# Moments, roots and scales of the last stage made for pairs of steps, rows finished three steps behind

**Profile.** One profiled execution on the slowest core, in us unless ns is written; L12 is line 12 of the kernel. 1 busy time (PEld: TensorE's weight loads), 2 busy tenths in 40 slices (PEclk: granted clock), 3 DMA queues, 4 the chain that ended last, 5 costly groups with the idle time before them and its releaser, 6 DMA issues.

```text
span 1326.3 us, 25677 instructions
## 1 busy us (share of the span) xinstructions
PE 1118.9 (84%) x6654; PEld 891.3 (67%) x6760; DVE 1020.1 (77%) x4022; ACT 841.2 (63%) x3439; POOL 819.4 (62%) x836
## 2 busy tenths in 40 slices
PE   2999999998999999998688778999549999999910
PEld 2888888887888888887566666777326555555500
DVE  5667777778888888887698889777788888888820
ACT  0665555566777777777467667888427777777720
POOL 5766666666555555550666656766006777677766
PEclk9999999999999999999799999999769999999965
DMA  3677677765666666665465556666418878888631
GB/s 84 181 218 214 211 213 212 217 207 190 223 225 224 223 224 224 223 223 207 140 182 177 182 168 182 189 193 190 143 32 266 267 265 264 269 265 264 205 113 41
DMA packets 161092, 263.16 MB, mean 198 GB/s; under 512 B 31293, under 2 KB 50155, under 8 KB 160947
## 3 DMA queue, kind: packets, MB, share of 16 engines
q1 hardware_dynamic: 131250, 222.47, 51.0%
q0 software_dynamic: 29696, 39.05, 11.9%
HBM read 143.79 MB, written 130.26 MB: 207 GB/s over the span
## 4 chain that ended last, share of the span: by engine, by line
PE 41%; POOL 18%; DVE 12%; issue 10%; ACT 9%; DMA 9%; SPq 1%; DVEq 0%; POOLq 0%; ACTq 0%
POOL out L659 16%; PE bank L730 13%; DMA heads_all<-src_cols 4%; DMA y_e<-src_cols 4%; PE bank L757 3%; PE bank L756 3%; PE bank L838 3%; ACT squares L958 3%; ACT squares_e L958 3%; PE bank L736 3%; PE bank L715 3%; PE bank L727 3%; PE bank L821 3%; PE bank L822 2%; DVE out_st L1263 2%
## 5 line engine op out<-in xcount | busy, mean ns | idle before, releaser
L730 PE MATMUL bank<-w_yz,x_t 128*128 128x256 f32 x1568 | 404.6, 381 | 8.8 <-DVE out_st L1263 5.2
L958 ACT ACTIVATE squares<-bank 128x256 bf16<-128x256 f32 (+1 forms) x784 | 291.7, 379 | 121.3 <-PE bank L730 121.2
L730 PEld LDWEIGHTS bank<-w_yz,x_t 128*128 128x128 f32 x1568 | 298.7, 191 | 55.5 <-issue 0.6
L659 POOL DMA_INDIRECT out<-rows,dst_inner x196 | 217.5, 1109 | 110.6 <-issue 66.3
L629 POOL DMA_INDIRECT ring<-y_rows,q_i x196 | 196.2, 1001 | 135.9 <-DMA ring<-src_rows 82.9
L588 POOL DMA_INDIRECT ring<-in_x,heads_all x196 | 185.9, 949 | 129.5 <-PE bank L736 84.4
L588 POOL DMA_INDIRECT ring<-in_x,src_i x196 | 185.3, 945 | 90.8 <-issue 52.5
L1263 DVE TENSOR_TENSOR out_st<-bank,s_z 128x256 f32<-128x256 f32 x392 | 166.2, 424 | 13.4
L958 ACT ACTIVATION_READ_ACCUMULATOR squares<-bank 128x1 f32 (+1 forms) x784 | 157.9, 201 | 0.0
L1258 DVE RECIPROCAL s_z<-root_z 128x2 f32<-128x2 f32 x392 | 63.3, 161 | 95.4 <-ACT root_z L973 91.4
L1242 DVE COPY x_t<-bank 128x512 f32<-128x512 f32 x148 | 101.4, 685 | 36.9 <-PE bank L715 36.9
(11 more groups left out here) (285 smaller groups left out, 2282.4 us busy)
## 6 DMA issues: line engine op xcount, KB each, us to landing
x_in<-in_x SPq DMA_DIRECT2D x195, 256.0 KB
out<-out_st SPq DMA_DIRECT2D x195, 256.0 KB, 2.1
src_rows<-delta SPq DMA_DIRECT2D x49, 256.0 KB
y_rows<-y_e SPq DMA_DIRECT2D x49, 256.0 KB, 2.6
node_rows<-node SPq DMA_DIRECT2D x49, 256.0 KB
h_rows<-delta SPq DMA_DIRECT2D x49, 256.0 KB, 2.4
ring<-src_rows SPq DMA_DIRECT2D x49, 256.0 KB, 4.1
ring<-node_rows SPq DMA_DIRECT2D x49, 256.0 KB, 4.1
```

Source lines behind the costliest of these rows:

```text
L659: pool.indirect_dma_start(out[:, :], bass.IndirectOffsetOnAxis(ap=dst_inner[0:EARLY, t:t + 1], axis=0), rows[0:EARLY, t, :], None, bounds_ ...
L730: mm = pe.matmul(bank[0:parts, b, j * 256:j * 256 + 256], x_t[:, k % 2, r:r + parts], w_yz[:, :], start=False, stop=True, skip_group_check ...
L958: return nc.scalar.activation(squares_to, in_, ACT.Square, scale=float(D) ** -0.5, accum_out=out1)
```

**Old kernel.**

| | us |
|---|---|
| runs, median (lowest to highest of 3) | 1330.23 (1329.49 to 1331.12) |
| the profiled execution's own time | 1328.07 |
| span of the profile, first to last instruction | 1326.3 |
| mean granted TensorE clock, share of full speed | 0.955 |

**Reference program.**

```python
# layer 0: messages of both ends, summed over the edges of a destination, then a linear update
messages = concat([x[src], x[dst]]) @ W_msg + b_msg
agg = segment_sum(messages, dst)
x = layernorm(x + concat([x, agg]) @ W_upd + b_upd)
# layer 1: attention over edges and one self loop for each of the 100000 nodes, 4 heads of 32 columns
h = (x @ W.T).reshape(n, 4, 32)
alpha = leaky_relu(a_src[src] + a_dst[dst], 0.2)      # a_src, a_dst: h times the attention vectors
e = exp(alpha - segment_max(alpha, dst)[dst]); e = e / segment_sum(e, dst)[dst]
out = segment_sum(h[src] * (e + 1.0), dst)
x = layernorm(x + out)                                # layernorm: (x - mean) / sqrt(var + 1e-5)
```

**Change tried.** Three things change in stage D. The moments, the root and the scales are made for two steps at once, an even one and the odd one after it, by operations of eight columns in place of four: `moments_of` and `root` in the even steps, `scales` in the odd ones (steps 0 and 1 and the last, 48, stay alone). `finish` runs three steps behind in place of two. The store of the last 18 partitions' rows, `store_late`, runs four steps behind in place of three. The temporary tiles are made for two steps. `norms` waits for the moments that read its half of `bn6`, in place of the scales.

```diff
--- before.py
+++ after.py
@@ -179,7 +179,7 @@
         x1_t = sb("x1_t", [P, ST * D])
 
         bn6 = sb("bn6", [P, 2, ST, 6])
-        cv_sum, m_diff, m_sq = sb("cv_sum", [P, ST]), sb("m_diff", [P, ST]), sb("m_sq", [P, ST])
+        cv_sum, m_diff, m_sq = sb("cv_sum", [P, 2, ST]), sb("m_diff", [P, 2, ST]), sb("m_sq", [P, 2, ST])
         mv = sb("mv", [P, 2, ST, 2])
         root_o = sb("root_o", [P, 2, ST])
         rstd = sb("rstd", [P, 2, ST])
@@ -301,6 +301,18 @@
             for v in range(NV):
                 step(v, v // 4, v % 4, d_group(v), d_prior(v))
 
+        def batch(v):
+
+            return v if v < 2 else 1 + v // 2
+
+        def steps_of(b):
+
+            return range(b, b + 1) if b < 2 else range(2 * b - 2, min(2 * b, NV))
+
+        def halves_of(b):
+
+            return slice(steps_of(b)[0] % 2, steps_of(b)[-1] % 2 + 1)
+
         def is_end(v):
             return isinstance(v, int) and v == NV - 1
 
@@ -530,8 +542,8 @@
                     load_x(ahead(g))
                 if v + 3 < NV:
                     load_d(v + 3)
-                if v >= 3:
-                    store_late(v - 3)
+                if v >= 4:
+                    store_late(v - 4)
                 if done is not None:
                     store_out(done)
 
@@ -548,7 +560,7 @@
 
             over_d_steps(step_d)
             store_sums(NV - 1)
-            for v in range(NV - 3, NV):
+            for v in range(NV - 4, NV):
                 store_late(v)
             load_late()
 
@@ -1077,15 +1089,15 @@
                 dst4 = x_t[:, k % 2, :].rearrange("p (j r) -> p j r", j=J)[:, :, 0:parts]
                 nc.scalar.copy(dst4, src4).then_inc(xt_ready, 1)
 
-            def root(v, s):
-                act.wait_ge(mv_made, v + 1)
-
-                atleast(act, rstd_made, v - 1)
-                nc.scalar.activation(root_o[:, s % 2, :], mv[:, s % 2, :, 1], ACT.Sqrt, bias=eps_col[:, 0:1]
-                                     ).then_inc(root_o_done, 1)
+            def root(b):
+                k = halves_of(b)
+                act.wait_ge(mv_made, b + 1)
+
+                atleast(act, rstd_made, b)
+                nc.scalar.activation(root_o[:, k, :], mv[:, k, :, 1], ACT.Sqrt, bias=eps_col[:, 0:1]).then_inc(root_o_done, 1)
 
             def finish(v):
-                act.wait_ge(norm_ready, v + 1)
+                act.wait_ge(norm_ready, batch(v) + 1)
                 act.wait_ge(sums_stored[v % 4], 16 * (v // 4 + 1))
                 if v < NV - 1:
                     act.wait_ge(summed, v * ST + ST + 1)
@@ -1099,21 +1111,22 @@
             def step_d(v, i, s, g, done):
                 if g is not None:
                     keep_xt_d(g)
-                if v > 3:
-                    finish(v - 2)
+                if v >= 5:
+                    finish(v - 3)
                 if done is not None:
                     dense_stats(done)
                 if v in (1, 2):
                     finish(v - 1)
                 if v < 2:
-                    root(v, v)
-                elif v > 2:
-                    root(v - 1, v - 1)
+                    root(v)
+                elif v >= 4 and v % 2 == 0:
+                    root(batch(v - 1))
 
             act.wait_ge(c4_made, NV)
             over_d_steps(step_d)
+            finish(NV - 3)
             finish(NV - 2)
-            root(NV - 1, NV - 1)
+            root(batch(NV - 1))
             finish(NV - 1)
             act.wait_ge(first_chain, 5)
             nc.scalar.activation(first_mv[:, 2:3], first_mv[:, 1:2], ACT.Sqrt, bias=eps_col[:, 0:1]).then_inc(first_root_done, 1)
@@ -1659,32 +1672,34 @@
                 k = s % 2
                 dve.wait_ge(total_made, v + 1)
 
-                atleast(dve, norm_ready, v - 1)
+                if v >= 2:
+                    dve.wait_ge(mv_made, batch(v - 2) + 1)
                 for j in range(ST):
                     last = v_.bn_stats(bn6[:, k, j, :], bank[:, 4 + s % 4, j * D:(j + 1) * D])
                 last.then_inc(stats_made, 1)
 
-            def moments_of(v, s):
-
-                k = s % 2
-                dve.wait_ge(stats_made, v + 1)
+            def moments_of(b):
+
+                k = halves_of(b)
+                dve.wait_ge(stats_made, steps_of(b)[-1] + 1)
                 v_.tensor_tensor(mv[:, k, :, 0], bn6[:, k, :, 1], bn6[:, k, :, 4], ALU.add)
-                v_.tensor_tensor(cv_sum[:, :], bn6[:, k, :, 2], bn6[:, k, :, 5], ALU.add)
-                v_.tensor_tensor(m_diff[:, :], bn6[:, k, :, 1], bn6[:, k, :, 4], ALU.subtract).then_inc(diff_made, 1)
-                dve.wait_ge(diff_made, v + 1)
-                v_.scalar_tensor_tensor(m_sq[:, :], m_diff[:, :], 0.25, m_diff[:, :], ALU.mult, ALU.mult).then_inc(m_sq_made, 1)
-                dve.wait_ge(m_sq_made, v + 1)
-                v_.scalar_tensor_tensor(mv[:, k, :, 1], cv_sum[:, :], 1.0 / D, m_sq[:, :], ALU.mult, ALU.add
+                v_.tensor_tensor(cv_sum[:, k, :], bn6[:, k, :, 2], bn6[:, k, :, 5], ALU.add)
+                v_.tensor_tensor(m_diff[:, k, :], bn6[:, k, :, 1], bn6[:, k, :, 4], ALU.subtract).then_inc(diff_made, 1)
+                dve.wait_ge(diff_made, b + 1)
+                v_.scalar_tensor_tensor(m_sq[:, k, :], m_diff[:, k, :], 0.25, m_diff[:, k, :], ALU.mult, ALU.mult
+                                        ).then_inc(m_sq_made, 1)
+                dve.wait_ge(m_sq_made, b + 1)
+                v_.scalar_tensor_tensor(mv[:, k, :, 1], cv_sum[:, k, :], 1.0 / D, m_sq[:, k, :], ALU.mult, ALU.add
                                         ).then_inc(mv_made, 1)
 
-            def scales(v, s):
-
-                k = s % 2
-                dve.wait_ge(root_o_done, v + 1)
-
-                atleast(dve, fin_made, v - 1)
+            def scales(b):
+
+                k = halves_of(b)
+                dve.wait_ge(root_o_done, b + 1)
+
+                atleast(dve, fin_made, steps_of(b)[0])
                 v_.reciprocal(rstd[:, k, :], root_o[:, k, :]).then_inc(rstd_made, 1)
-                dve.wait_ge(rstd_made, v + 1)
+                dve.wait_ge(rstd_made, b + 1)
                 v_.scalar_tensor_tensor(shift[:, k, :], mv[:, k, :, 0], -0.5, rstd[:, k, :], ALU.mult, ALU.mult
                                         ).then_inc(norm_ready, 1)
 
@@ -1694,19 +1709,19 @@
 
                     edge_sum(v, 1)
                     if v > 0:
-                        scales(v - 1, v - 1)
+                        scales(v - 1)
                     self_part(v, s)
                     edge_sum(v, 2)
                     edge_sum(v, 3)
                     weight(v + 1)
                     if v < 2:
                         norms(v, v)
-                        moments_of(v, v)
+                        moments_of(v)
                     if done is not None:
                         finish_dense(done)
                     return
-                if v > 3:
-                    scales(v - 2, s + 2)
+                if v >= 5 and v % 2 == 1:
+                    scales(batch(v - 2))
                 edge_sum(v, 1)
                 self_part(v, s)
                 edge_sum(v, 2)
@@ -1714,7 +1729,8 @@
                 edge_sum(v, 3)
                 if done is not None:
                     finish_half(done, 0)
-                moments_of(v - 1, s + 3)
+                if v % 2 == 0:
+                    moments_of(batch(v - 1))
                 if done is not None:
                     finish_half(done, 1)
                 if not is_end(v):
@@ -1722,10 +1738,10 @@
 
             weight(0)
             over_d_steps(step_d)
-            scales(NV - 2, NV - 2)
+            scales(batch(NV - 2))
             norms(NV - 1, NV - 1)
-            moments_of(NV - 1, NV - 1)
-            scales(NV - 1, NV - 1)
+            moments_of(batch(NV - 1))
+            scales(batch(NV - 1))
             first_weights()
 
 
```

**Predicted.** It took a loop between ACT and VectorE to set stage D's 5.76 us step, with POOL following; 46 steps x 0.39 saved 17.9 us, less 4.9 for POOL's later start, -13.0 in all: 1317.3 us, range 1312 to 1327.

**Effect.** Run time went down by 0.65%.

The changed kernel took 1321.63 us (median of 4 runs, 1321.25 to 1322.86) against 1329.86 for the kernel before in the same runs: a ratio of 0.9935, 95% interval 0.9922 to 0.9947, 8.2 us less. A second comparison later gave 0.9953 (0.9937 to 0.9968). The forecast was 1317.3, within 1312 to 1327, so the sign and the range hold; of the 13 us forecast 6 to 8 came.

The account below looks back on a forecast made before the run.

Parts of the forecast that it names:

- The loop and its two kinds of step: Stage D, ACT and VectorE: 5.76 us a step becomes 5.10 in even and 5.64 in odd steps, 0.39 less on average.
- the DMA share: Stage D: the DMA share rises from 0.84 to 0.90 with the shorter steps.
- POOL follows VectorE: Stage D: POOL is held until VectorE's long operations end, so its step shortens with VectorE's, from 5.76 to 5.37 us.
- the first rival: Stage D scatters: POOL keeps 5.76 us a step, 0.6 being a fixed charge, and ends 4.9 late: 1335 us; chance 0.11.
- the step of 5.34 that I gave TensorE: Stage D: TensorE's own step without waiting for VectorE is about 5.34 us, the next limit with hardly a margin.
- The sum: Whole kernel: 17.9 us saved over 46 steps less 4.9 for POOL's later start, net -13.0 us.
- the two long stalls: POOL's list: stalls of 4.08 and 2.94 us belong to places in the list and stay.
- The argument for SP: SP's late stores and loads: no cost, since POOL needs the loads only after twelve or more remaining scatters, 15 us.
- 46 x 0.39 = -17.9: POOL from step 2 to step 48: 46 steps at VectorE's pace, each 0.39 us shorter, save 17.9 us.
- the late start: POOL's scatters of step 2: rows finished one step later, so POOL starts about 4.9 us later.
- The rival in which POOL regains its late start: POOL has its stalls while it would wait anyway, so up to 17.9 us are gained: 1312.3 us; chance 0.12.
- the rival with half the gain: Stage D: TensorE waits or POOL collisions leave about 0.2 us a step, -4.3 us net: 1326 us; chance 0.18.

Follow-up runs that it names:

- the lag alone: The kernel before with rows finished three steps behind, moments, root and scales still made for single steps of four columns: 1315.88 us, ratio 0.9892.
- the pairs with scales first: The changed kernel with a pair's scales moved from the odd step to the end of the even step before, ahead of the weight operation: 1319.39 us, ratio 0.9940.

**Why the prediction was right, and what it mis-sized.**

**The loop and its two kinds of step** were right: 5.10 and 5.64 us forecast, 5.07 and 5.60 measured, with the waits at both halves of the odd step. So were the small price of eight columns and the DMA share.

**POOL follows VectorE**: right for this change, not as a rule. Its step went from 5.76 to 5.34 and, with the lag alone, to 5.18, while VectorE issued the same long operations; in the pairs with scales first it gained only 1.35 of 7.5 us. A fixed charge of 0.6 us for scattering beside VectorE, the first rival, is excluded. So are TensorE and DMA as limits of the changed kernel: the step of 5.34 that I gave TensorE from two distances was too long, since it went along at 5.18 and, for stretches of several steps, at 5.13 in the experiments.

The Trainium skill's page "SBUF — State Buffer" (on the two separate sides) has the two engines exclude each other for a whole instruction. In the lag-alone rows the scatter at 1106.74 and VectorE's weight operation at 1106.82 run side by side, 0.99 and 0.68 us long, neither longer than alone; in the earlier trace rows the scatter that began 0.25 us into that operation took 0.30 more. So VectorE was not held for the whole of a scatter that had begun first. POOL's lengthening fits a POOL that is held only if VectorE is at work when a scatter begins.

VectorE seems to be held too, by little. Its rows and POOL's with the lag alone, in two steps:

```profile
1108.01 0.22 DVE L1689 SCALAR_TENSOR_TENSOR shift<-mv,rstd 128x4 f32<-128x4 f32 x1
1108.04 0.99 POOL L659 DMA_INDIRECT out<-rows,dst_inner  x1 [0.30 <-issue]
...
1144.14 0.99 POOL L659 DMA_INDIRECT out<-rows,dst_inner  x1 [0.30 <-issue]
1144.19 0.16 DVE L1689 SCALAR_TENSOR_TENSOR shift<-mv,rstd 128x4 f32<-128x4 f32 x1
```

In the steady steps a scatter begins 0.01 to 0.04 us after the shift; the shift takes 0.20 to 0.23 us and the step 5.17 to 5.20. In the four steps behind POOL's second stall the scatter begins before it; the shift takes 0.16 and the step 5.14 to 5.15. So VectorE alone could go at some 5.15, and the 5.18 of this kernel is POOL's pace, which VectorE keeps. That the scatter lengthens the shift is read from these rows; no run tries it by itself.

**The sum** was 7.8 us too good for the profiled pair, -13.0 against -5.2. The step of it that failed is the one on POOL's list behind the start:

- "the two long stalls belong to places in its list, I take it, and stay": they stay in place, not in length. The last grew by 3.7 us, because the loads now fall into it. The argument for SP ("nothing") looked only at who needs the loads, not at what they delay.
- "46 x 0.39 = -17.9": from the first scatter of step 2 to that of step 46 POOL saved 256.02 - 240.85 = 15.2 us, over 44 steps. Two steps are scattered after VectorE has ended and gain nothing (0.8 us). In the 44, VectorE gained 0.42 a step, 18.5 us, but POOL before had 0.6 us a step to make up for stalls (44 x 5.755 + 4.7 of stalls = 258.0, and it took 256.0); after it has too little to do so, and its first pairs were longer (44 x 5.335 + 4.6 = 239.4, and it took 240.9). Against 44 x 0.39 that is 2.0 us missing.
- the late start, +4.9 forecast, +6.3 measured; 1.0 of it lies ahead of the change, since POOL's very first scatter came at 995.23 in place of 994.22, so the term itself was +5.3.

3.7 + 0.8 + 2.0 + 1.4 = 7.9 us. The rival in which POOL regains its late start went the other way: it lost more. That the time still fell into the range is in part luck: -5.2 is nearer to the -4.3 of the rival with half the gain than to -13.0, but not for that rival's reason. It had a step gain of 0.2, and VectorE's was 0.42; the loss came at the start and in the stalls.

**What to carry to other kernels.**

When a step is bound by a loop through two engines, look for the one hand-over that closes it and move that: making the scales a few instructions earlier gave more than batching them, without the price of finishing a step later. An engine that runs its list without waits keeps every late start to the end, so a lag costs about a step there (5.3 us here). And when one chain becomes faster, ask which transfers it now releases earlier and into whose narrow place they fall.

**What was not expected of the hardware.**

POOL has stalls at fixed places of its list for which the profile shows no wait (ahead of the 17th scatter of stage D in most kernels, of the 94th and the 187th in all). Ahead of the last two the program has no wait either. The last took 2.9 to 3.0 us in the eight traces in which the late loads were issued long before it, in its last 1.2 us or after it, and 6.58, 6.64, 6.94 and 7.20 in the four in which they were issued up to 4 us before it.

The Trainium skill, "Runtime: NRT & Kernel Launch", section on instruction fetch, says that a sequencer streams its instructions in blocks by a DMA queue of its own, at a cost that is mostly hidden. That would fit stalls at fixed places which wait behind other transfers; no row here shows the fetch itself, so it is not shown, and on this list the stalls took 0.7 to 7.2 us.
